# One table of neighbour bits for own and near tiles, and the own tiles' last hop two tiles at a time behind the last first hops

**Profile.** One profiled execution on the slowest core, in us unless ns is written; L12 is line 12 of the kernel. 1 busy time (PEld: TensorE's weight loads), 2 busy tenths in 40 slices (PEclk: granted clock), 3 DMA queues, 4 the chain that ended last, 5 costly groups with the idle time before them and its releaser, 6 DMA issues.

```text
span 604.1 us, 18516 instructions; the slowest of 8 cores (584.4 to 604.1 us)
## 1 busy us (share of the span) xinstructions
PE 447.0 (74%) x7713; PEld 424.0 (70%) x7713; DVE 410.8 (68%) x1357; ACT 359.9 (60%) x468; POOL 293.4 (49%) x296
## 2 busy tenths in 40 slices
PE   0127778657987769878668878697999889798880
PEld 0116678646977759877658768696889788797780
DVE  5554797559869599856479865949586859573113
ACT  5646577659477637976657765365648666571110
POOL 2000011327587827826235888878865875702301
PEclk9998979869798859987868989799989899799586
DMA  8999999989999998899999998778697897100000
GB/s 250 301 336 339 337 345 339 338 303 275 329 333 341 338 335 282 271 325 339 306 365 325 342 340 298 270 253 299 228 327 250 305 315 265 51 3 2 2 3 23
DMA packets 15999, 160.56 MB, mean 266 GB/s; under 512 B 4970, under 2 KB 5898, under 8 KB 6410
## 3 DMA queue, kind: packets, MB, share of 16 engines
q0 software_dynamic: 10208, 120.12, 59.2%
q1 hardware_dynamic: 5700, 39.17, 19.4%
HBM read 160.07 MB, written 3.01 MB: 270 GB/s over the span
## 4 chain that ended last, share of the span: by engine, by line
PE 30%; DMA 28%; issue 12%; ACT 9%; POOL 8%; DVE 7%; SPq 3%; another core or an unknown queue 2%; POOLq 0%; DVEq 0%; ACTq 0%
DMA raw<-adj,listed 14%; PE ps_hop L751 12%; DMA raw<-adj_own 12%; PE ps_hop L836 8%; ACT signs L618 7%; PE ps_pack L736 3%; PE ps_hop L846 3%; POOL listed_bits L494 3%; DMA listed_bits<-bits,listed 2%; POOL raw L483 2%; PE ps_hop L773 2%; DVE marks L1003 2%; SPq L421 1%; SPq L435 1%
## 5 line engine op out<-in xcount | busy, mean ns | idle before, releaser
L618 ACT ACTIVATE signs<-raw 128x4096 uint8<-128x4096 uint32 x74 | 267.0, 3608 | 0.1
L751 PE MATMUL ps_hop<-x_parts,planes 128*128 128x193 bf16 x2368 | 261.7, 273 | 4.8 <-DVE planes L1028 2.8
L751 PEld LDWEIGHTS ps_hop<-x_parts,planes 128*128 128x128 fp8e4 x2368 | 228.9, 109 | 12.2 <-issue 3.7
L1003 DVE TENSOR_SCALAR marks<-raw 128x4096 uint8<-128x4096 f32 x74 | 170.0, 2297 | 63.1 <-DMA raw<-adj_own 36.6
L483 POOL DMA_INDIRECT raw<-adj,listed x58 | 105.0, 1810 | 132.7 <-ACT signs L618 80.8
L736 PE MATMUL ps_pack<-pow,marks 128*128 128x16 bf16 x2368 | 71.4, 171 | 102.7 <-DVE marks L1003 102.7
L736 PEld LDWEIGHTS ps_pack<-pow,marks 128*128 128x128 fp8e4 x2368 | 68.2, 97 | 110.5 <-DVE marks L1003 110.0
L494 POOL DMA_INDIRECT listed_bits<-bits,listed x58 | 98.9, 1704 | 16.7 <-issue 15.7
L836 PE MATMUL ps_hop<-u_parts,near_wide 128*128 128x64 bf16 x1443 | 56.2, 202 | 14.8 <-issue 8.1
L529 POOL TENSOR_SCALAR spread_y<-norm 128x2 f32<-128x2 f32 (+1 forms) x19 | 11.1, 585 | 111.8 <-ACT squares L664 110.6
L836 PEld LDWEIGHTS ps_hop<-u_parts,near_wide 128*128 128x128 fp8e4 x1443 | 53.0, 104 | 17.6 <-issue 17.5
(11 more groups left out here) (164 smaller groups left out, 450.3 us busy)
## 6 DMA issues: line engine op xcount, KB each, us to landing
raw<-adj_own SPq DMA_DIRECT2D x16, 2064.0 KB, 21.5
x_raw<-x SPq DMA_DIRECT2D x4, 512.0 KB, 7.5
bits<-saved_bytes SPq DMA_DIRECT2D x1, 1664.0 KB
bits<-saved_bytes SPq DMA_DIRECT2D x1, 1024.0 KB
raw<-adj,listed POOLq DMA_INDIRECT x58
listed_bits<-bits,listed POOLq DMA_INDIRECT x58
out<-result SPq DMA_DIRECT2D x2, 128.0 KB, 2.3
w_agg<-w SPq DMA_DIRECT2D x4, 16.0 KB, 16.5
```

The source lines that it names most:

```text
L618: act.activation(signs[:, :], raw[:, n % RAWS, 0:HALF].bitcast(U32), ACT.Sign, accum_out=nonzero[:, n // 2, n % 2:n % 2 + 1]).then_inc(cou ...
L751: mm = pe.matmul(ps_hop1[:, t % 2, 0:PARTS], planes[:, t % 2, b, :], x_parts[:, b, 0:PARTS], start=b == 0, stop=b == BLOCKS - 1, skip_grou ...
L1003: dve.tensor_scalar(marks[:, n % 2].bitcast(U8), raw[:, n % RAWS, 0:HALF], 1.0, 64.0, ALU.is_equal, ALU.mult).then_inc(marked, 1)
```

**Starting point.**

- time, median of 3 runs: 602.92 us (600.86 to 606.73)
- time of the profiled execution: 606.16 us
- its span, slowest core (core 6): 604.1 us
- spans of the 8 cores: 584.4 to 604.1 us
- mean granted TensorE clock, core 6: 0.874
- busy: TensorE, VectorE, ScalarE, GpSimd: 447.0, 410.8, 359.9, 293.4 us
- row gathers `raw`, GpSimd: 58, 105.0 us busy
- bit gathers `listed_bits`, GpSimd: 58, 98.9 us busy
- chain by engine: PE 30%, DMA 28%, issue 12%, ACT 9%, POOL 8%, DVE 7%

**Reference program.**

```python
deg = clip(adj.sum(axis=1) + 1, 1)
out = relu(concat([x, (adj @ x + x) / deg]) @ W0 + b0)
x = layernorm(x + out / max(norm(out), 1e-12))      # first hop
y = x
for k in range(2):                                  # second and last hop
    y = tanh(concat([adj @ y, y]) @ W1[k])
return layernorm(x + y)
```

**Change tried.** The two tables become one with 336 bytes a node, stored once all 42 half tiles of own and near nodes are saved (step 42). One gather a tile brings the bits for both groups; it runs at the steps of the former near gathers. VectorE widens the near part and, for the first 21 tiles, then the own part, and signals both at once. The second-hop products of the first eight tiles with the own planes leave steps 24 to 31 for steps 50 to 54, and those of the other 13 go from steps 49 to 61 to steps 55 to 63. The own tiles' share of the last hop leaves steps 69 to 76, one tile each, for steps 75 to 78, two tiles each. GpSimd issues a step's bit gathers behind its arithmetic, where the first of them stood ahead of it.

```diff
@@ -30,7 +30,7 @@
 NH = 2 * TILES
 TB = P // 8
 
-ROWS = (OWN * TB, NEAR * TB)
+ROW = SAVED * TB
 PARTS = 3 * D + 1
 RAWS = 4
 CATS = 4
@@ -76,22 +76,20 @@
 READY_FROM = [0, 7, 11, 23]
 
 
-TABLE_TILES = (SAVED, TILES)
-TABLE_AT = ([24 + t if t < OWN else 41 + t for t in range(SAVED)], [50 + 2 * t // 3 for t in range(TILES)])
-HOP2_AT = {(g, t): max(TABLE_AT[g][t], TURN_Y[t // 2] + 2 + t % 2) for g in range(2) for t in range(TABLE_TILES[g])}
+BITS_AT = [50 + 2 * t // 3 for t in range(TILES)]
+HOP2_AT = {(g, t): max(BITS_AT[t], TURN_Y[t // 2] + 2 + t % 2) for g in range(2) for t in range(TILES if g else SAVED)}
 HOP2 = sorted(HOP2_AT, key=lambda item: (HOP2_AT[item], item[1], item[0]))
 HOP2_POS = {item: i for i, item in enumerate(HOP2)}
-ORDER = [[t for of, t in HOP2 if of == g] for g in range(2)]
-BITS_RING = (4, 8)
+BITS_RING = 8
 WIDE_RING = 7
-GATHER_AT = {(g, t): TABLE_AT[g][t] - 3 for g, t in HOP2}
-WIDEN_AT = {(0, t): HOP2_AT[0, t] - 1 for t in ORDER[0]}
-for i, t in enumerate(ORDER[1]):
-    WIDEN_AT[1, t] = max(TABLE_AT[1][t] - 1, HOP2_AT[1, ORDER[1][i - WIDE_RING]] + 1 if i >= WIDE_RING else 0)
+GATHER_AT = [at - 3 for at in BITS_AT]
+WIDEN_AT = [max(at - 1, HOP2_AT[1, t - WIDE_RING] + 1 if t >= WIDE_RING else 0) for t, at in enumerate(BITS_AT)]
 U_RING = 20
 LAST_STEP = max(HOP2_AT.values())
 
 OWN_AT = HOP2_AT[0, SAVED - 1] + 1
+
+OWN_HOP3_AT = 2 * TILES + 1
 
 
 def list_of(t):
@@ -142,15 +140,15 @@
         marks = sb("marks", [P, 2, HALF], F8)
         signs = sb("signs", [P, HALF], U8)
         saved_at = place()
-        saved_bytes = [sb(f"saved_bytes{g}", [P, BLOCKS, ROWS[g]], U8) for g in range(2)]
+        saved_bytes = sb("saved_bytes", [P, BLOCKS, ROW], U8)
         far_bytes = sb("far_bytes", [P, 2, BLOCKS, TB], U8)
         planes_at = place()
         planes = sb("planes", [P, 2, BLOCKS, P], F8)
         parts_at = place()
         x_parts = sb("x_parts", [P, BLOCKS, PARTS + 1], BF16)
         cat = sb("cat", [P, CATS, 2, 2 * D], F32)
-        listed_bits = [sb(f"listed_bits{g}", [P, BITS_RING[g], ROWS[g]], U8) for g in range(2)]
-        no_bits = sb("no_bits", [1, ROWS[1]], U8)
+        listed_bits = sb("listed_bits", [P, BITS_RING, ROW], U8)
+        no_bits = sb("no_bits", [1, ROW], U8)
         near_wide = sb("near_wide", [P, WIDE_RING, NEAR, P], F8)
         u_parts = sb("u_parts", [P, U_RING, 3 * D], BF16)
         y_own = sb("y_own", [P, OWN * D], F32)
@@ -368,10 +366,8 @@
         CONSTS = 16
 
         def bytes_of(t):
-            if t < OWN:
-                return saved_bytes[0][:, :, t * TB:(t + 1) * TB]
             if t < SAVED:
-                return saved_bytes[1][:, :, (t - OWN) * TB:(t - OWN + 1) * TB]
+                return saved_bytes[:, :, t * TB:(t + 1) * TB]
             return far_bytes[:, t % 2]
 
         def y_of(q):
@@ -391,8 +387,8 @@
         def list_steps(k):
             return [(r, k - at) for r, at in enumerate(LIST_AT) if 0 <= k - at < LIST_STEPS]
 
-        def items_at(k, steps):
-            return [item for item in HOP2 if steps[item] == k]
+        def tiles_at(k, steps):
+            return [t for t in range(TILES) if steps[t] == k]
 
         d_turned_in = (ps_pack[:, :], ps_hop1[:, 1])
         DENSE = [(layer, J) for layer in range(3) for J in range(BLOCKS if layer < 2 else OWN)]
@@ -439,12 +435,10 @@
 
 
             sp.wait_ge(no_bits_ready, 1)
-            for g in range(2):
-                sp.dma_start(bits[g][N:N + 1, :], no_bits[:, 0:ROWS[g]]).then_inc(bits_stored[g], 16)
-            for g in range(2):
-                sp.wait_ge(bytes_saved, 2 * (OWN, SAVED)[g])
-                sp.dma_start(bits[g][0:N, :].rearrange("(p b) s -> p (b s)", b=BLOCKS),
-                             saved_bytes[g][:, :, :].rearrange("p b s -> p (b s)")).then_inc(bits_stored[g], 16)
+            sp.dma_start(bits[N:N + 1, :], no_bits[:, :]).then_inc(bits_stored, 16)
+            sp.wait_ge(bytes_saved, 2 * SAVED)
+            sp.dma_start(bits[0:N, :].rearrange("(p b) s -> p (b s)", b=BLOCKS),
+                         saved_bytes[:, :, :].rearrange("p b s -> p (b s)")).then_inc(bits_stored, 16)
             for side in range(2):
                 sp.wait_ge(out_ready, side + 1)
                 tiles = slice(side * OWN // 2, (side + 1) * OWN // 2)
@@ -484,16 +478,15 @@
                                         bass.IndirectOffsetOnAxis(ap=listed[:, 1 + half, t:t + 1], axis=0),
                                         bounds_check=2 * N - 1, oob_is_err=False).then_inc(raw_landed[n % RAWS], 16)
 
-            def load_bits(g, t):
-                i = ORDER[g].index(t)
-                if i == 0:
-                    pool.wait_ge(bits_stored[g], 32)
+            def load_bits(t):
+                if t == 0:
+                    pool.wait_ge(bits_stored, 32)
                     pool.wait_ge(own_listed, 16)
-                if i >= BITS_RING[g]:
-                    pool.wait_ge(wide_ready[g], i - BITS_RING[g] + 1)
-                pool.indirect_dma_start(listed_bits[g][:, i % BITS_RING[g], :], None, bits[g],
+                if t >= BITS_RING:
+                    pool.wait_ge(wide_ready, t - BITS_RING + 1)
+                pool.indirect_dma_start(listed_bits[:, t % BITS_RING, :], None, bits,
                                         bass.IndirectOffsetOnAxis(ap=node[:, t:t + 1], axis=0),
-                                        bounds_check=N, oob_is_err=False).then_inc(bits_landed[g][i % BITS_RING[g]], 16)
+                                        bounds_check=N, oob_is_err=False).then_inc(bits_landed[t % BITS_RING], 16)
 
             pool.memset(w_agg[:, :, :], 0.0)
             pool.memset(w_self[:, :, :], 0.0).then_inc(w_cleared, 1)
@@ -549,8 +542,6 @@
                 pool.tensor_tensor(lo, rest[:, 0:w], mid, ALU.subtract).then_inc(u_split, 1)
 
             for k in range(LAST_STEP + 1):
-                for g, t in items_at(k, GATHER_AT)[:1]:
-                    load_bits(g, t)
                 for q in pair_at(k, SPREAD_AT):
                     pool.wait_ge(moments_ready, q + 1)
                     pool.wait_ge(rnorm_ready, q + 1)
@@ -563,8 +554,8 @@
                 for m in round_at(k - 2):
                     if ROUNDS[m][1] is not None:
                         split_u(ROUNDS[m][1])
-                for g, t in items_at(k, GATHER_AT)[1:]:
-                    load_bits(g, t)
+                for t in tiles_at(k, GATHER_AT):
+                    load_bits(t)
                 if 2 * OWN <= k + RAWS < NH:
                     load_raw(k + RAWS)
 
@@ -826,12 +817,11 @@
                     pe.wait_ge(list_ready, LISTS)
 
             def hop2(g, t):
-                i = ORDER[g].index(t)
-                pe.wait_ge(wide_ready[g], i + 1)
+                pe.wait_ge(wide_ready, t + 1)
                 pe.wait_ge(u_split, t // 2 + 1)
                 for j in range(OWN, SAVED) if g else range(OWN):
                     free_lists(j // 8)
-                    lhs = near_wide[:, i % WIDE_RING, j - OWN] if g else own_wide[:, t, j]
+                    lhs = near_wide[:, t % WIDE_RING, j - OWN] if g else own_wide[:, t, j]
                     for n in range(3):
                         mm = pe.matmul(ps_hop2[:, j // 8, j % 8 * D:(j % 8 + 1) * D], lhs, u_of(t)[:, n * D:(n + 1) * D],
                                        start=first_in(j // 8), stop=t == (SAVED if j < OWN else TILES) - 1 and n == 2,
@@ -862,8 +852,9 @@
                     hop1(*HOP1_AT[k], (1,))
                 if k in HOP1_LATE:
                     hop1(*HOP1_LATE[k])
-                for g, t in items_at(k, HOP2_AT):
-                    hop2(g, t)
+                for g, t in HOP2:
+                    if HOP2_AT[g, t] == k:
+                        hop2(g, t)
                 if k == OWN_AT + 1:
                     pe.wait_ge(x1_own_ready, 1)
                     for p in range(OWN // 2):
@@ -880,8 +871,8 @@
                     for p in range(OWN // 2):
                         pe.matmul(ps_hop2[:, 0, p * P:(p + 1) * P], x1T_own[:, p * P:(p + 1) * P], w_self[:, 1, :],
                                   start=p == 0, stop=False, skip_group_check=True)
-                if 0 <= k - OWN_AT - 7 < OWN:
-                    hop3([k - OWN_AT - 7])
+                if 0 <= k - OWN_HOP3_AT < OWN // 2:
+                    hop3(range(2 * (k - OWN_HOP3_AT), 2 * (k - OWN_HOP3_AT) + 2))
 
             pe.wait_ge(bytes_saved, NH)
             pe.wait_ge(x1_cleared, 1)
@@ -1028,18 +1019,18 @@
                 return dve.tensor_scalar(to[:, :, bit * TB // 4:(bit + 1) * TB // 4], words, shift, 0x40404040, op,
                                          ALU.bitwise_and)
 
-            def widen(g, t):
-                i = ORDER[g].index(t)
-                dve.wait_ge(bits_landed[g][i % BITS_RING[g]], 16 * (i // BITS_RING[g] + 1))
-                words = listed_bits[g][:, i % BITS_RING[g], :].bitcast(U32).rearrange("p (j a) -> p j a", a=TB // 4)
-                if g == 0:
```

(29 more changed lines are left out.)

**Forecast.** From the 50th step the kernel was taken as bound by TensorE and GpSimd together, before that by transfers. Terms -3, -2.7 and +1.9 us sum to -3.8 us: 599 us, range 590 to 608 us.

**Effect.** The kernel now needs 1.2% more time.

The changed kernel takes 610.76 us in the median of 5 runs (608.20 to 645.28), against 602.92 us before. The ratio is 1.012 with a 95% interval of 1.0073 to 1.0167, so it is slower by 7.2 us (4.4 to 10.1 us).

The account below looks back on a forecast made before the run.

Parts of the forecast that it names:

- gathers taken off GpSimd: 21 gathers removed: eight in the transfer-bound part give about 0, the other 13, between 355 and 460 us, give -3 us.
- the last hop: Last-hop products of the eight own tiles, in the chain behind the end of the stream: moving them gives -2.7 us.
- the moved products: Second-hop products of the first eight own tiles, moved into steps 50 to 63: 5.6 us, two thirds absorbed, so +1.9 us.
- about 0: Ahead of the 50th step, where the stream fills the DMA engines: removing eight gathers gives about 0.
- The few pieces of GpSimd in the chain: Between 355 and 460 us: two or three own-table gathers counted in the chain, 1.00 us each, with some issue time: -3 us.
- -3.4 us: Behind the stream: four groups of 24 last-hop matmuls ahead of the last first-hop group at 546.92 us leave it, -3.4 us.
- +0.7 us: Behind the stream: of the new pairs, one tile more comes ahead of the turn of the last tile, +0.7 us.
- strongest way to the other side: TensorE paces the stream from step 50: 5.6 us products plus 5.6 us VectorE, no GpSimd gain, 609 us; slower chance 0.18.

**Why the prediction was wrong.**

The forecast was 599 us, as a sum of -3 us for gathers taken off GpSimd, -2.7 us for the last hop, and +1.9 us for the moved products. The kernel takes 610.76 us, ratio 1.012 (1.0073 to 1.0167): slower, and outside of 590 to 608 us.

The kernel became slower for two reasons of about the same size: 192 matmuls moved into a stretch that TensorE paces cost 4 to 6 us, and the merged table, which was to give 3 us, cost time instead, 3.2 us of it in GpSimd's closing drain. So two steps of the forecast failed: the two thirds of the moved products that TensorE's idle time was to take, and the 3 us for GpSimd. Lengths of stretches below are means of the 8 cores of a profiled execution.

**The main cause in the stream: 192 matmuls went from a stretch paced by transfers into the one that TensorE paces, at nearly full price.** The forecast had this move and its 5.6 us, and then let TensorE's idle time take two thirds of it. That step failed. Moved alone, on the kernel before, these products made it 4.4 us slower (two runs; 5.7 us by the mean over the cores) and lengthened steps 48 to 66 from 144.3 to 150.2 us, with a standard error of 1.7 us. With nearly all of them left out of the changed kernel, its ratio falls from 1.012 (1.0147 when run again) to 1.0049, which is 4 to 6 us.

The idle time was little of a reserve. Over steps 48 to 66, mean of the 8 cores, TensorE is idle for 23.5 us before and 25.5 us with the change and its 192 more matmuls; on core 6, 9.6 us (before) and 10.0 us (after) of its waits from 360 to 480 us are short gaps of "issue" ahead of the second-hop products. The changed kernel without most of these products shows some reserve: its stretch is 2.9 us shorter and TensorE idle for 27.3 us, so there the products took 1.8 us out of the idle time and added 2.9 us.

In the stretch that they left the products had cost nothing: with them alone moved away, step 36 comes at 262.2 us in place of 261.2 us. The changed kernel is 2.7 us ahead at step 36 and loses 4.1 us from 36 to 48. That fits the table of 2,688 KB, which is now stored at once where 1,024 KB of it used to be stored early, but this was not tested apart. The forecast's "about 0" for the transfer-bound part is right within 1.4 us. The Trainium skill, in "Perfetto Trace Analysis", section "Optimization Strategy", says that a kernel can have several regimes in which the most-contended engine changes, and that interleaving them can help. This trace agrees, in the reverse: with the change the DMA share is 0.99 from 300 to 360 us and 0.73 from 420 to 480 us, and moving TensorE's work alone from the first kind of stretch to the second lengthened the second by 5.9 us.

**Gathers taken off GpSimd: -3 us forecast, none seen.** The work did go: GpSimd's busy time from 360 to 420 us fell from 51.08 to 33.46 us. But GpSimd was full and not the pace: its wait for ScalarE's count ahead of the row gathers grew from 7.0 to 24.3 us (360 to 480 us, core 6), and ScalarE's wait for TensorE's packing from 12.1 to 23.6 us. The few pieces of GpSimd in the chain before had been read as a price, though relieving GpSimd only lengthened its waits. With nearly all the moved products left out, steps 48 to 66 still take 146.0 us against 144.3 us before, so no saving of the merged table is seen there. As a whole it cost time: with both moves made but the two tables kept, the ratio is 1.0034 (0.9993 to 1.0075), and with the merged table 1.012 and 1.0147 on other chips, which is 5 to 7 us more, uncertain by some 4 us. The closing drain (below) is 3.2 us of that, and the rest was not located. That VectorE's added widening or the late first gather is the main loss of steps 48 to 66 is spoken against by the move of the products alone, which has neither and lengthens them as much.

**The last hop behind the last first-hop products: -2.7 us forecast; the sign is probably right, the terms are not.** The forecast took four tiles out of the chain ahead of the last first-hop products, -3.4 us, and let one come back behind them, +0.7 us. In the traces (mean of the 8 cores) steps 66 to 73, which four tiles leave, take 45.0 us before and 45.4 us with the last hop moved alone, and TensorE's idle time there grows from 3.8 to 5.9 us. Only the tile right at the last first-hop products shows: from step 73 to their end it takes 6.8 us in place of 7.5 us.

Behind them stand 820 matmuls in place of 700 up to the last product, and the time is the same, 38.0 us, with the last hop moved alone, and 36.8 us with the change. Part of this is idle time used, 7.2 us in place of 8.4 us. The other part is the clock, which the forecast did not have: the granted clock of this stretch is 0.86 or 0.87 in the two kernels with the last hop of before and 0.94 to 0.98 in all with the new one. The same stretch on core 6 before (start:end, length, busy us and count of PE, PEld, DVE, ACT and POOL, granted clock, DMA share, GB/s):

```profile
549.60:589.60 40.00, 31.91 (x701) 29.91 (x698) 7.41 (x30) 6.73 (x23) 7.46 (x20) 0.79 0.01 3
```

and with the change:

```profile
553.50:589.50 36.00, 28.75 (x820) 27.38 (x816) 7.41 (x30) 6.69 (x23) 7.48 (x20) 1.00 0.01 3
```

Here 119 matmuls more take TensorE 3.16 us less of busy time, at 2.4 GHz throughout (1.00) and not at a mix of 1.2 and 2.4 GHz (0.79). In all, the stretches that the move touches became 0.2 us shorter by it alone and 1.6 us shorter in the changed kernel. The times say more, ratio 0.9936 (0.9891 to 0.9982) for the last hop moved alone, but this hangs on which runs are counted, and where such a gain would lie isn't shown.

**Not in the forecast at all: 3.2 us at the very end.** GpSimd's closing drain takes 7.9 us in place of 3.5 us, the same on all 8 cores within 0.04 us, and the span ends only behind it: 17.8 us after the last product in place of 14.6 us. All kernels with the GpSimd program of before end after 14.6 or 14.7 us, and those with the gathers of the change after 17.7 or 17.8 us, with 43 memsets added or without. So the merged gathers, which were to relieve GpSimd, cost 3.2 us where nobody waits for a gather. What in them lengthens the drain is open: with 21 other gathers added it took 5.5 us.

The forecast's strongest way to the other side was nearest to what happened: all 5.6 us on the chain and nothing of GpSimd's time coming back. But it put 5.6 us for VectorE's work on top, of which no run shows so much, and lacked the drain; and its terms, 602.9 + 5.6 + 5.6 - 2.7, give 611.4 us and not the 609 us named. That it came near is in part luck. Stretch by stretch, +4.6 us in steps 48 to 66, +3.2 us at the end, +4.1 and -2.7 us around the storing of the table, -1.9 us behind the stream and +0.3 us elsewhere make the +7.6 us of the profiled executions, beside the 7.2 us of the times.

**What to carry to other kernels.**

Before work is moved, mark for both ends of the move what paces that stretch; from a stretch paced by transfers into one paced by an engine, it can cost nearly its full time even where that engine shows 14 to 18% idle; look first what the idle time waits for. A nearly full engine is not the pace for that reason: look at what it waits for when it is relieved. And read the last 20 us engine by engine after each change of a program, since a closing drain that was hidden behind another engine can become the end. Last, work put into the waits of TensorE can also raise the clock of what follows: compare the granted clock before a gain is put down to the work alone.

**What was not expected of the hardware.**

- GpSimd's closing drain has a fixed length for each set of gathers, equal on all cores within 0.04 us: 3.5 us with 58 row and 58 bit gathers, 7.9 us with 58 and 37, 5.5 us with 58, 37 and 21 into a spare tile. Forty-three more memsets don't change it. The last gather was issued at 532.9 us and the drain began at 599.2 us on core 6, so it doesn't wait for data of a gather still under way there.
- Before the change TensorE's matmuls were busy for 103.55 of the 120 us from 360 to 480 us (86%, core 6) and its weight loads for 98.96 (82%), and there was little room for 192 matmuls more. The Trainium skill, in "Perfetto Trace Analysis", section "Identifying the Most-Contended Engine", judges TensorE's headroom by the busy share of weight loads, beside the share of peak arithmetic, and not by that of matmuls. Here that share would have misled as much as the other: of the 18% left by the weight loads little more was usable than of the 14% left by the matmuls, as the 192 matmuls lengthened the stretch by 5.9 us, about their own 5.6 us.
- With the last hop moved, TensorE's granted clock behind the last first-hop products is 0.94 to 0.98 in place of 0.86 or 0.87, as mean of 8 cores, in every profiled execution: the moved matmuls shortened TensorE's idle time there from 8.4 to 7.2 us, and 820 matmuls took no longer than 700.
